# A buffer of its own for the sixteen expert halves of stage two, filled by four transfers

### Which function is being tuned?

```python
x = x + tanh(g_xattn[0]) * sliding_window_attention(layernorm(x), ctx, ctx)
x = x + tanh(g_ffn[0])   * moe_0(layernorm(x))      # 32 experts of 128 hidden, the best 8 of each token, 1 shared
x = x + tanh(g_xattn[1]) * cross_attention(layernorm(x), ctx)
x = x + tanh(g_ffn[1])   * moe_1(layernorm(x))      # 8 experts of 256 hidden, the best 2 of each token, 2 shared

# moe_1
scores = softmax(xt @ gate_w.T)
_, idx = top_k(scores + gate_bias, 2)
weights = take_along_axis(scores, idx, axis=1)
for e in range(8):
    gate_e = sum(where(idx == e, weights, 0.0), axis=1)
    h = silu(xt @ w1[e].T) * (xt @ w3[e].T)
    y = y + gate_e[:, None] * (h @ w2[e].T)
z = silu(xt @ sw1.T) * (xt @ sw3.T) @ sw2.T         # shared experts
return y + z
```

### Which lines change?

Stage one keeps its ring of four places (`sw0`). Stage two gets `sw1` with room for all sixteen halves. They are fetched by four transfers of four halves each, issued by SyncE during cross-attention, once the expert outputs of stage one have been added (`yg0`, whose memory `sw1` shares, is then free). TensorE waits once for all four transfers, and reads one number per block instead of two. The tables `needed` and `freed` are built for stage one only. `prob1` and `p1t` of cross-attention move to the start of its memory, where `yg0` was.

```diff
+        rt_sw = ExitStack()
+        sw0 = sb("sw0", [P, W_RING, WCOLS], F32, rt_sw)
+        rt_sw.close()
+        sw1 = sb("sw1", [P, 2 * E1, WCOLS], F32, rt_sw)
+        rt_sw.close()
+        yg0 = sb("yg0", [P, Y_TILES, TOP0, DIM], F32, rt_sw)
+        rt_sw.close()
...
         def sparse_tensor(pe, L, m):
             first, blocks, halves = FIRST[L], BLOCKS[L], 1 + L
+            sw = (sw0, sw1)[L]
...
                 pe.wait_ge(m.acc, m.n["acc"] + 12)
-            loads = {}
+                pe.wait_ge(s_sw1, 16 * SW1_LOADS)
+            ring = (W_RING, 2 * E1)[L]
 
             def block_numbers(i):
-                slot[i] = pe.value_load(wslot[0:1, i:i + 1], min_val=0, max_val=W_RING - halves)
-                if L == 1:
-                    loads[i] = pe.value_load(needed[0:1, i:i + 1], min_val=16, max_val=16 * (E0 + 2 * E1))
+                slot[i] = pe.value_load(wslot[0:1, i:i + 1], min_val=0, max_val=ring - halves)
...
                 if k % halves == 0:
-                    if L == 1:
-                        pe.wait_ge(s_sw, loads[i])
                     if i + 2 < blocks:
                         slots_transposed(i + 2)
...
-        def sparse_sync(sp, L, m, w_in):
+        def sparse0_sync(sp, m, w_in):
...
+        def experts1_loaded(sp, w_in):
+
+            sp.wait_ge(s_yadd, TOP0 * TILES)
+            n = 2 * E1 // SW1_LOADS
+            for g in range(SW1_LOADS):
+                sp.dma_start(sw1[:, n * g:n * g + n, :],
+                             w_in[SH1 + n * g:SH1 + n * g + n].rearrange("u p c -> p u c")).then_inc(s_sw1, 16)
+
+        def gates1_stored(sp, m):
+            sp.wait_ge(m.cw, m.n["cw"] + 1)
+            sp.dma_start(rows[1].rearrange("(t p) c -> p t c", p=P)[:, :, DIM:DIM + E1], cw[:, :, 0:E1]).then_inc(m.rows, 16)
...
                 if b >= 2:
                     rows_stored(sp, 1, m, b - 2)
+            experts1_loaded(sp, w1_in)
             for b in (2, 3):
                 rows_stored(sp, 1, m, b)
...
             sync_a1(sp, moe[1])
-            sp.wait_ge(A["o"], TILES)
-            sparse_sync(sp, 1, moe[1], w1_in)
+            gates1_stored(sp, moe[1])
```

More of the change, by code:

```diff
@@ L37 @@
 LAG = XG_RING
+SW1_LOADS = 4
 FIRST, PFIRST = (0, BLOCKS[0]), (0, PAIRED[0])
@@ L178, in gated_xattn_moe_kernel @@
         xg = sb("xg", [P, XG_RING, ROW[1]], F32, rt)
-        sw = sb("sw", [P, W_RING, WCOLS], F32, rt)
         lg = sb("lg", [P, TILES, E0], F32, rt)
@@ L191, in gated_xattn_moe_kernel @@
         rmx = sb("rmx", [P, TILES], F32, rt)
+        rt_sw = ExitStack()
[5 more added lines that the diff above has]
+        rt_sw.close()
         rt.close()
         a1 = ExitStack()
-        yg0 = sb("yg0", [P, Y_TILES, TOP0, DIM], F32, a1)
+        prob1 = sb("prob1", [P, TPB, SEQ], F32, a1)
+        p1t = sb("p1t", [P, TPB, SEQ], F32, a1)
         craw = sb("craw", [P, 2, CH, SEQ], F32, a1)
@@ L199, in gated_xattn_moe_kernel @@
         aenc = sb("aenc", [P, CH, SEQ], F32, a1)
-        prob1 = sb("prob1", [P, TPB, SEQ], F32, a1)
-        p1t = sb("p1t", [P, TPB, SEQ], F32, a1)
         hq = sb("hq", [P, CH, SEQ], F32, a1)
@@ L339, in gated_xattn_moe_kernel @@
         s_sw = sem("expert_loaded")
+        s_sw1 = sem("experts1_loaded")
         s_xg = [sem(f"gathered_{i}_") for i in range(XG_RING)]
@@ L1233, in rows_stored, with expert_load @@
             sp.dma_start(rows[L].rearrange("(t p) c -> p t c", p=P)[:, ts, 0:DIM], xn[:, ts, :]).then_inc(m.rows, 16)
-        def expert_load(sp, L, w_in, v):
+        def expert_load(sp, w_in, v):
             if v:
-                sp.wait_ge(s_sw, 16 * (E0 * L + v))
-            sp.dma_start(sw[:, v % W_RING], w_in[(SH0, SH1)[L] + v]).then_inc(s_sw, 16)
-        def sparse_sync(sp, L, m, w_in):
+                sp.wait_ge(s_sw, 16 * v)
+            sp.dma_start(sw0[:, v % W_RING], w_in[SH0 + v]).then_inc(s_sw, 16)
+        def sparse0_sync(sp, m, w_in):
             for v in range(W_RING):
[L1244 to L1247, removed]
+                expert_load(sp, w_in, v)
             sp.wait_ge(m.exp, m.n["exp"] + 1)
[L1249 to L1253, removed]
+            for e in range(E0 - W_RING):
+                sp.wait_ge(s_sy, sp.value_load(freed[0:1, e:e + 1], min_val=UNITS + 1, max_val=UNITS + FIRST[0] + BLOCKS[0]))
+                expert_load(sp, w_in, e + W_RING)
+        def experts1_loaded(sp, w_in):
[7 more added lines that the diff above has]
+            sp.dma_start(rows[1].rearrange("(t p) c -> p t c", p=P)[:, :, DIM:DIM + E1], cw[:, :, 0:E1]).then_inc(m.rows, 16)
         class Chain:
@@ L1363, in gather_lists @@
                                     ALU.is_ge).then_inc(m.bexp, 1)
-            nc.vector.tensor_scalar(freed[0:1, 0:ne], scan[0:1, at, 16:16 + ne], float(halves), float(UNITS + FIRST[L]),
-                                    ALU.mult, ALU.add)
+            if L == 0:
+                nc.vector.tensor_scalar(freed[0:1, 0:ne], scan[0:1, at, 16:16 + ne], 1.0, float(UNITS), ALU.mult, ALU.add)
             dve.wait_ge(m.tab, m.n["tab"] + 1)
@@ L1375, in gather_lists @@
             link(nc.vector.tensor_scalar(row_e[:, 0:cols], bank[4][0:1, 0:cols], float(ne - 1), None, ALU.min))
-            nc.vector.tensor_scalar(needed[:, 0:cols], row_e[:, 0:cols], 16.0 * halves, 16.0 * (halves + E0 * L), ALU.mult, ALU.add)
+            if L == 0:
+                nc.vector.tensor_scalar(needed[:, 0:cols], row_e[:, 0:cols], 16.0, 16.0, ALU.mult, ALU.add)
             link(nc.vector.tensor_scalar(expert[:, 0:cols], row_e[:, 0:cols], float(halves), None, ALU.mult))
-            op = nc.vector.tensor_scalar(wslot[:, 0:cols], expert[:, 0:cols], W_RING - 1, None, ALU.bitwise_and)
+            op = nc.vector.tensor_scalar(wslot[:, 0:cols], expert[:, 0:cols], (W_RING, 2 * E1)[L] - 1, None, ALU.bitwise_and)
             if L == 1:
@@ L2016, in _ @@
                 rows_stored(sp, 0, moe[0], b)
-            sparse_sync(sp, 0, moe[0], w0_in)
+            sparse0_sync(sp, moe[0], w0_in)
             sp.wait_ge(s_sye, BLOCKS[0])
```

### What does the profiler show before the change?

How to read it: one execution, slowest core, us unless ns; L and a number is a source line. 1 busy time by engine, 2 the same in 40 slices (tenths; PEclk the granted TensorE clock), 3 DMA queues, 4 the chain that set the end, 5 groups by cost and what they waited for, 6 DMA issues and landing times.

```text
span 1088.8 us, 20608 instructions
## 1 busy us (share of the span) xinstructions
PE 911.9 (84%) x5524; PEld 711.6 (65%) x5525; DVE 701.8 (64%) x1978; ACT 441.5 (41%) x1031; POOL 546.5 (50%) x581
## 2 busy tenths in 40 slices
PE   3368888887658999999999907889999997998883
PEld 3367777777546888888888504655656564786672
DVE  5669999997796865555555268675857256443334
ACT  4558888893053444434444202022223223232220
POOL 7246655644005755555552677878600001787641
PEclk9769999998668999999999968979999997999997
DMA  8960000003103776676777874343300020466648
GB/s 247 223 122 2 1 0 0 0 2 108 44 1 87 233 221 209 217 221 208 217 185 130 291 238 133 97 141 101 107 1 20 1 77 19 84 110 136 135 67 246
DMA packets 75225, 127.44 MB, mean 117 GB/s; under 512 B 12480, under 2 KB 52032, under 8 KB 75008
## 3 DMA queue, kind: packets, MB, share of 16 engines
q0 software_dynamic: 21264, 48.02, 19.4%
q1 hardware_dynamic: 32240, 57.47, 17.4%
q10 hardware_dynamic: 21632, 20.85, 5.5%
HBM read 80.62 MB, written 36.77 MB: 108 GB/s over the span
## 4 chain that ended last, share of the span: by engine, by line
PE 54%; DVE 21%; DMA 8%; issue 7%; POOL 6%; ACT 2%; SPq 2%; DVEq 0%; ACTq 0%; POOLq 0%
PE bank L917 17%; PE bank L932 9%; PE bank L1622 5%; POOL yg L1199 4%; DVE ptl L621 4%; PE bank L906 4%; DMA sw<-in_w 4%; PE bank L427 2%; PE bank L1522 2%; DVE nmax L613 2%; PE bank L925 2%; DVE hot_hi L1341 2%; PE bank L1557 2%; PE bank L1681 2%; PE bank L1582 2%
## 5 line engine op out<-in xcount | busy, mean ns | idle before, releaser
L1182 POOL DMA_INDIRECT xg<-token_rows,gather_idx x198 | 191.7, 968 | 209.1 <-PE bank L906 86.4
L917 PE MATMUL bank<-sw,xgt 128*128 x948 | 244.9, 381 | 0.4 <-issue 0.4
L917 PEld LDWEIGHTS bank<-sw,xgt 128*128 128x128 f32 x948 | 165.4, 191 | 15.5 <-issue 0.8
L1199 POOL DMA_INDIRECT yg<-slot_rows,slot_of x128 | 142.1, 1110 | 59.9 <-issue 34.7
L1011 ACT ACTIVATE ssil<-bank 128x128 f32<-128x128 f32 x237 | 65.8, 278 | 210.8 <-PE bank L917 210.8
L932 PE MATMUL bank<-sw,sht 128*128 x474 | 145.2, 389 | 0.1
L1103 DVE COPY xgt<-bank 128x256 f32<-128x256 f32 x198 | 83.9, 424 | 85.7 <-PE bank L906 77.2
L1116 DVE COPY sht<-bank 128x128 f32<-128x128 f32 x237 | 69.2, 292 | 107.1 <-PE bank L925 106.6
L549 ACT ACTIVATE prob<-bank,nmax 128x256 f32<-128x256 f32 x256 | 111.7, 511 | 7.1 <-DVE nmax L613 7.1
L427 PE MATMUL bank<-consts,prob 128*128 128x128 f32 x512 | 84.0, 289 | 34.0 <-DVE ptl L621 31.5
L613 DVE TENSOR_REDUCE nmax<-bank 128x2 f32<-128x512 f32 x128 | 87.7, 686 | 17.3 <-PE bank L414 16.8
(11 more groups left out here) (225 smaller groups left out, 1632.2 us busy)
## 6 DMA issues: line engine op xcount, KB each, us to landing
slot_rows<-ysb ACTq DMA_DIRECT2D x79, 256.0 KB, 3.5
sw<-in_w SPq DMA_DIRECT2D x48, 384.0 KB
kst<-khl SPq DMA_DIRECT2D x32, 224.0 KB, 5.3
token_sums<-zeros SPq DMA_DIRECT2D x2, 2176.0 KB, 13.3
token_rows<-xn SPq DMA_DIRECT2D x8, 512.0 KB, 4.2
sums<-token_sums SPq DMA_DIRECT2D x8, 512.0 KB, 7.6
xg<-token_rows,gather_idx POOLq DMA_INDIRECT x198, 3.6
x<-in_x SPq DMA_DIRECT2D x4, 512.0 KB, 6.0
```

Of the source, the lines that this page charges most:

```text
L917: mm = pe.matmul(bank[2 + k % 2][:, 0:2 * FF], xgt[:, i % 3, c * P:(c + 1) * P], w[:, :, c, :], start=(c == 0), stop=(c == CH - 1))
L1182: nc.gpsimd.indirect_dma_start(xg[:, (first + i) % XG_RING, 0:ROW[L]], None, rows[L], bass.IndirectOffsetOnAxis(gather_idx[:, i:i + 1], 0) ...
L1199: nc.gpsimd.indirect_dma_start(yg[:, t % Y_TILES, j, :], None, ybuf[L], bass.IndirectOffsetOnAxis(slot_of[:, t, j:j + 1], 0)).then_inc(s_y ...
```

### How fast was the old version?

| what | before |
|---|---|
| time, median of 3 | 1089.28 us |
| the profiled execution's span | 1088.8 us |
| TensorE matmul busy | 911.9 us (84%) |
| TensorE weight load busy | 711.6 us (65%) |
| VectorE busy | 701.8 us (64%) |
| GpSimd busy | 546.5 us (50%) |
| ScalarE busy | 441.5 us (41%) |
| first and last gate/up matmuls of stage two (L917), start | 925.7 and 1061.1 us |
| transfers into `sw` in stage two (L1239), first and last issue | 885.7 and 1035.6 us |

### What did the forecast say?

Stage two was taken as bound by TensorE, its flow broken by the weight ring; 1089.3 − 12.9 (ring) − 1 (register load) = 1075.4 us, predicted as 1075.5 us, range 1071.0 to 1080.0.

### Did it help?

The edit saved 1.6% of the run time.

The changed kernel takes 1072.88 us (median of four runs, 1070.25 to 1073.8) against 1088.86 us (median of four runs, 1086.03 to 1089.52) for the kernel before. The ratio is 0.9838, with a 95% interval of 0.9811 to 0.9865, so it is 1.6% faster. The profiled execution has a span of 1070.7 us, 18.1 us less than the 1088.8 us before. Single runs of one kernel lie up to some 12 us apart here (1084.89 to 1096.6 us in one group of the kernel before), so the stage is read from the traces.

The account below looks back on a forecast made before the run.

Parts of the forecast that it names:

- the register load: Stage two on TensorE: one of two register loads per block goes, counted as 1 us, not the full 0.18 us per block.
- the number of places: Stage two's weight ring: fetches held until an expert is done outlast the remaining blocks; 12.9 us lost over 15 blocks.
- the end to follow the last block as before: After stage two's last block: scatter, load of the sums and store follow as before, so the whole gain reaches the end.
- The transfers cost nothing: During cross-attention: four added transfers, 6.29 MB, run while DMA engines are idle, some 100 us before the first block; no cost.
- The feared case: SyncE's queue holds the transfers until 886 us; at 95 GB/s they delay the first block 26 us: 1102 us; slower given 0.03.

### Why was the prediction right, and where a term was off?

Forecast were 1075.5 us in a range of 1071.0 to 1080.0, by 12.9 us from the waits for weights in the ring of four places and 1 us from the register load that TensorE saves per block. Measured were 1072.88 us, 16.0 us below the kernel before.

**The main cause is the number of places, as said.** The prediction held that an expert's halves could be fetched only once the expert two places before was done, that this fetch outlasted the blocks left, and that TensorE lost 12.9 us to it. Run with sixteen places but with the old one-by-one transfers, register loads and waits, the kernel took 1077.34 us against 1089.62 us, and 35 of stage two's 39 blocks took 112.56 us instead of 124.88 us: 12.3 us. The old kernel's trace accounts for it: five waits of 6.8 us in all, and five blocks behind them that took 3.94, 3.98, 4.08, 3.95 and 5.63 us, 21.6 us instead of 16.0 at 3.2 us each, which makes 12.4 us. The ten blocks beside them, without their waits, took 32.5 us instead of 32.0. In all five, a gap of 0.78 to 0.96 us before a weight load stands where TensorE reads its two numbers per block. A part of the last one is the clock, which fell to about half for some 4 us behind the longest wait, 2.30 us. The mechanism is shown from the other side too: with the ring of four kept and the two halves of an expert fetched by one transfer, the waits fell from 6.8 to 1.1 us, the 35 blocks took 115.96 us, and the kernel took 1079.28 us against 1093.58 us on the same chip.

**The step that was off is the register load.** It was put at 1 us instead of the full 0.18 us per block, "because GpSimd's gather and scatter need about as long per block". With a second register load put back alone, the changed kernel took 1078.64 us, and its 35 blocks 111.77 us instead of 106.24: the load is worth 5.5 us, 0.16 us per block. The working had the larger figure at hand. For 15 of the blocks it had reckoned a loss of 12.9 us at the usual 3.21 us per block and of 15.6 us at the best of 3.03 us, and took the first; they fell from 61.01 to 45.51 us, 15.5 us less. The reason given for 1 us did not hold. GpSimd's pair takes 3.19 us per block and TensorE's block now 3.03 us, but GpSimd issues its gathers eight blocks ahead, and for the last eight blocks it has scatters alone. Its lag, some 5.6 us over 35 blocks (an estimate: 35 times 0.16 us), is less than two blocks of the eight, and it never reached TensorE, which was busy for all 55.00 us from 986 to 1041 us. With many more blocks it might; no run here shows it. The timeline of GpSimd in the changed kernel:

```profile
1027.37 1.59 POOL L1166 DMA_INDIRECT token_sums<-ysb,scatter_idx  x1 [0.30 <-issue]
1029.27 0.99 POOL L1187 DMA_INDIRECT xg<-token_rows,gather_idx  x1 [0.30 <-issue]
1030.56 1.59 POOL L1166 DMA_INDIRECT token_sums<-ysb,scatter_idx  x1 [0.30 <-issue]
...
1039.86 1.55 POOL L1166 DMA_INDIRECT token_sums<-ysb,scatter_idx  x1 [1.22 <-DMA token_sums<-ysb,scatter_idx]
...
1044.50 1.55 POOL L1166 DMA_INDIRECT token_sums<-ysb,scatter_idx  x1 [1.01 <-DMA token_sums<-ysb,scatter_idx]
1046.44 1.55 POOL L1166 DMA_INDIRECT token_sums<-ysb,scatter_idx  x1 [0.39 <-issue]
```

Up to 1030.56 us it works without a wait, 1030.56 − 1027.37 = 3.19 us per block. Two of its last scatters then wait for a scatter before them to land, and the last one starts 1046.44 − 1033.84 = 12.6 us behind the last transpose, where it was 1064.80 − 1053.07 = 11.7 us before. From the last transpose to the last addition of the sums it is 1065.17 − 1033.84 = 31.33 us, and it was 1083.24 − 1053.07 = 30.17 us before: 1.2 us of the 19.2 us gained until then are given back at the end. The forecast had put nothing there, as it took the end to follow the last block as before.

**The transfers cost nothing, as said, and their early place brings nothing.** TensorE was busy for all 30.00 us of the stretch from 800 to 830 us in both kernels. With the four transfers issued only after cross-attention the kernel took 1072.32 us, and the 35 blocks the same 106.24 us. The feared case, that SyncE's queue holds the transfers until 886 us and that they then move at 95 GB/s and delay the first block by 26 us, would therefore not have come out: issued at 883 us, they had moved by about 902 us, and the third block waited for gathered rows at 924 us. The 95 GB/s were far too low; the slices of that run show 390 to 424 GB/s in the middle.

**That the time came out so near is in part luck.** In the traces the stage gained 18.6 us, not 13.9: the load and the little beside it gave 6.3 us instead of 1, the places 12.3 us instead of 12.9. The end gave 1.2 us back, and the first blocks began 0.6 us earlier, which makes the 18.1 us between the two spans. The medians show only 16.0 us. Timed runs are 1.8 to 1.9 us longer than their spans in all runs on record, so the profiled execution before, of 1088.8 us, stands for about 1090.7 us (an estimate), 1.8 us above its median, and the one after, 1072.58 us, is 0.3 us below its own; with these, 16.0 and 18.1 us agree. Both lie in the interval of the ratio, 14.7 to 20.6 us of 1088.86 us.

### What carries over to other kernels?

A ring for weights has to be sized by the shortest run of blocks between two refills: where a refill (7.0 to 8.6 us here) outlasts the work that is left behind the release, each one stalls TensorE, and the stalls cost nearly twice their idle time (6.8 us of waits, 12.3 us in all), in part because the register loads behind a stall have nothing to hide behind. Before memory is spent on more places, try to fetch what belongs together in one transfer, which alone brought 8.9 of the 12.3 us. On an engine that is busy throughout, a register load in the loop need not be free because the matmuls around it are long: one load per block left no gap here, a second in the same place cost 0.16 us per block. Count the loads per place, and test one by doubling it. Judge it by the time of a block and not by the engine's busy time, which was 55.00 of 55.00 us either way.

### What did the runs show of the hardware?

- A register load from SBUF on TensorE's queue, the second of two in one place, cost 0.16 us per block in the flow of blocks (35 blocks in 111.77 us instead of 106.24), and 0.54 us at the first block, right behind a wait. A wait against a register that was met already cost 0.4 us or less over 35 blocks.
- TensorE's granted clock stayed at 1.00 behind waits of 0.68 to 1.47 us. Among the blocks of stage two it fell once, behind the wait of 2.30 us and a gap of 0.59 us soon after it (of the 3 us from 1038 to 1041 us TensorE was busy for 0.79 us), to 0.63 and 0.54 for about 4 us. The Trainium skill (TensorE: Matmul & The Clock Gate, section What's actually happening) tells of two states of this clock, of which the idle one is 1.2 GHz of 2.4; the 0.54 of the trace is near that lower level.
- The four transfers of 1.57 MB moved at 399 to 416 GB/s in their middle slices (3 us each) of the kernel after, into SBUF, while TensorE was busy throughout (20.00 us from 814 to 834 us). The page of transfers for 780 to 900 us:

```profile
GB/s 81 3 0 0 0 5 0 0 0 0 0 24 328 416 403 399 402 299 6 0 0 0 0 0 0 0 0 5 5 0 0 0 0 0 16 159 0 0 5 0
```
